# The second layer's feed-forward on halves in 16 bits: weights and inputs split in two, three partial products each, the second product two chunks behind

**Profile.** The page is one execution under the profiler, slowest core; times in us unless marked ns, Lnnn a source line. Parts: engine busy times, 40 slices in busy tenths (PEclk is TensorE's granted clock), DMA queues, the critical chain, the costliest instruction groups (busy, mean ns, idle before and its releaser), DMA issues. The chain is left out here.

```text
span 3335.6 us, 60159 instructions
## 1 busy us (share of the span) xinstructions
PE 2704.1 (81%) x23884; PEld 1584.7 (48%) x23884; DVE 2294.6 (69%) x5634; ACT 1462.4 (44%) x2396; POOL 862.3 (26%) x567
## 2 busy tenths in 40 slices
PE   1289979979879879879988997978787885988886
PEld 0145535535435435444543553545565762555554
DVE  3687877777877777778778787755654215578776
ACT  1546645655654654664674564433332011222221
POOL 1442242242342242233224123101111402111100
PEclk6699989989989989989998998998887897998998
DMA  3170071071063045027018007113100743012100
GB/s 87 49 205 2 20 215 27 2 220 41 2 181 80 2 131 129 2 76 184 2 35 222 6 7 197 27 36 115 32 20 13 247 151 107 26 38 70 38 7 19
DMA packets 152182, 256.01 MB, mean 77 GB/s; under 512 B 26687, under 2 KB 94936, under 8 KB 143320
## 3 DMA queue, kind: packets, MB, share of 16 engines
q1 hardware_dynamic: 148830, 243.77, 26.2%
q0 software_dynamic: 3072, 8.39, 0.8%
HBM read 156.34 MB, written 95.79 MB: 76 GB/s over the span
## 5 line engine op out<-in xcount | busy, mean ns | idle before, releaser
L825 ACT ACTIVATE eb<-bank,small 128x512 f32<-128x512 f32 x512 | 352.1, 688 | 671.6 <-DVE junk L874 671.3
L874 DVE TENSOR_SCALAR_CACHE_REDUCE junk<-bank 128x512 f16<-128x512 f32 x512 | 350.7, 685 | 218.0 <-PE bank L754 211.7
L754 PE MATMUL bank<-kT,qbd 128*32 128x512 f16 x6144 | 434.5, 389 | 5.0 <-ACT eb L825 4.9
L772 PE MATMUL bank<-feat,kron 128*128 128x512 f16 x1536 | 428.9, 389 | 0.0
L883 DVE SCALAR_TENSOR_TENSOR pb<-bank,eb 128x512 f32<-128x512 f32 x512 | 350.8, 685 | 44.5 <-issue 44.5
L784 PE MATMUL bank<-ident,pb 128*128 128x128 f32 x2048 | 316.6, 278 | 17.9 <-DVE pb L888 10.6
L888 DVE TENSOR_SCALAR pb<-pb,small 128x512 f32<-128x512 f32 x512 | 310.5, 606 | 17.9
L784 PEld LDWEIGHTS bank<-ident,pb 128*128 128x128 f32 x2048 | 257.2, 143 | 137.3 <-DVE pb L888 38.3
L837 ACT ACTIVATE ptT<-bank 128x512 f32<-128x512 f32 x512 | 304.4, 594 | 15.6 <-PE bank L784 15.6
L794 PE MATMUL bank<-ptT,vv 128*64 128x64 f32 x8192 | 266.9, 224 | 50.5 <-ACT ptT L837 50.5
L424 POOL TENSOR_SCALAR qbd<-qhl,cols 128x512 f16<-128x512 f16 x224 | 170.2, 777 | 492.9 <-PE bank L754 492.9
(11 more groups left out here) (288 smaller groups left out, 4565.9 us busy)
## 6 DMA issues: line engine op xcount, KB each, us to landing
feat_scratch<-stage SPq DMA_DIRECT2D x64, 1024.0 KB, 5.8
feat<-feat_scratch SPq DMA_DIRECT2D x64, 1024.0 KB, 10.6
stage<-in_boxT SPq DMA_DIRECT2D x32, 256.0 KB, 11.0
w1e<-in_w1T SPq DMA_DIRECT2D x8, 1024.0 KB, 6.0
w2e<-in_w SPq DMA_DIRECT2D x8, 1024.0 KB, 9.0
stage<-in_ctxT SPq DMA_DIRECT2D x8, 512.0 KB, 10.7
stage<-in_boxT SPq DMA_DIRECT2D x32, 128.0 KB, 12.4
xin<-in_xT SPq DMA_DIRECT2D x8, 512.0 KB, 14.5
```

Of the source, the lines that this page charges most:

```text
L754: last = pe.matmul(Sb[t % 2][32 * i:32 * i + 32, :], qbd[:, g, x, i, j, :], kT[:, y, 4 * g + i, :], start=(x == y), stop=(x == 1))
L772: last = pe.matmul(G, kron[:, x, HT * g:HT * (g + 1), :].rearrange("p h i -> p (h i)"), feat[:, q % SLOTS, j, y, :], start=False, stop=(x ...
L825: act.activation(eb[:, t % 2, :], Sb[t % 2][:, :], ACT.Exp, bias=small[:, t % 2, 3:4], scale=LOWER).then_inc(s["exp"])
L874: dve.tensor_scalar(junk[:, t % 2, :], Sb[t % 2][:, :], -LOWER, None, ALU.mult, ALU.min, accum_out=small[:, t % 2, 3:4]).then_inc(s["top"])
```

**Starting point.**

| | before |
|---|---|
| measured, median of three | 3341.82 us |
| the profiled execution's own time | 3337.44 us |
| its span in the trace | 3335.6 us |
| PE busy | 2704.1 us (81%) |
| DVE busy | 2294.6 us (69%) |
| ACT busy | 1462.4 us (44%) |
| POOL busy | 862.3 us (26%) |
| granted TensorE clock, mean | 0.906 |

**Reference program.**

```python
h = jnp.square(jax.nn.relu(jnp.einsum('bsd,fd->bsf', x, W_fc)))   # x layer-normed; W_fc 1024 x 256
y = jnp.einsum('bsf,df->bsd', h, W_proj)                          # W_proj 256 x 1024
def step(mem, _):
    reset = spike_fn(mem - THRESHOLD)
    mem_new = BETA * mem + y - reset * THRESHOLD
    spk = spike_fn(mem_new - THRESHOLD)
    return (mem_new, spk)
mem0 = jnp.zeros_like(y)
_, spks = jax.lax.scan(step, mem0, None, length=NUM_STEPS)
return jnp.sum(spks, axis=0) / NUM_STEPS
...
x = x + jnp.tanh(g_xattn[1]) * _L1_xattn_ref(_layernorm(x, axis=-1), ctx_1024, ctx_1024, ...)
x = x + jnp.tanh(g_ffn[1]) * _L1_ffn_ref(_layernorm(x, axis=-1), L1_ffn_W_fc, L1_ffn_W_proj)
```

**Patch.** The two weight matrices are loaded as f32 into a scratch tile in the self-attention stage and split there into a high and a low f16 half (two ScalarE copies and two VectorE subtractions of 128x2048), scaled by 8 and by 32. The transposed input `yT` gets a high half (the ScalarE copy that was there) and a low half (a new VectorE subtraction for each of two tiles). The hidden chunk is now: ReLU on ScalarE into `hr`, square on VectorE into `h32`, high half on ScalarE, low half on GpSimd; `hr` and `h32` have two buffers. Each product becomes three f16 products (high x high, high x low, low x high). The second product runs two chunks behind the first. GpSimd's fetch for the next batch and its bias addition, so far free to run ahead, are tied to steps 2 and 5.

```diff
-            wfc = sb(outer, "wfc", [P, C, FF])
-            wpr = sb(outer, "wpr", [P, FF // P, D])
+            wfc = sb(outer, "wfc", [P, 2, C, FF], F16)
+            wpr = sb(outer, "wpr", [P, 2, FF // P, D], F16)
...
                     for N in STEPS:
+                        if N == 4:
+                            act.wait_ge(m["ffn_in"], 32)
+                            for i, w in enumerate((wfc, wpr)):
+                                act.activation(w[:, 0, :, :].rearrange("p k n -> p (k n)"), ffn32[:, i, :], ACT.Copy,
+                                               scale=RAISE[("wfc", "wpr")[i]]).then_inc(m["ffn_hi"])
...
                     for N in STEPS:
+                        if N == 6:
+                            for i, w in enumerate((wfc, wpr)):
+                                dve.wait_ge(m["ffn_hi"], i + 1)
+                                dve.scalar_tensor_tensor(w[:, 1, :, :].rearrange("p k n -> p (k n)"), ffn32[:, i, :],
+                                                         RAISE[("wfc", "wpr")[i]],
+                                                         w[:, 0, :, :].rearrange("p k n -> p (k n)"), ALU.mult, ALU.subtract)
...
+                SPLIT = ((0, 0), (0, 1), (1, 0))
...
                 def project_pe(m, i):
-                    pe.wait_ge(l["h"], NF * m + i + 1)
+                    pe.wait_ge(l["h_hi"], NF * m + i + 1)
+                    pe.wait_ge(l["h_lo"], NF * m + i + 1)
...
                     for t in range(KT):
-                        last = pe.matmul(bank[2 + t // 2][:, t % 2 * D:(t % 2 + 1) * D], hb[:, i, t * P:(t + 1) * P],
-                                         wpr[:, i, :], start=False, stop=(i == NF - 1 and t % 2 == 1))
+                        for w, x in SPLIT:
+                            last = pe.matmul(bank[2 + t // 2][:, t % 2 * D:(t % 2 + 1) * D], hb[:, i, x, t * P:(t + 1) * P],
+                                             wpr[:, w, i, :], start=False, stop=(i == NF - 1 and t % 2 == 1 and w == 1))
...
-                        matmul(bank[i % 2][:, :], [(wfc[:, c, i * P:(i + 1) * P], yT[:, m % 2, c, :])
-                                                   for c in range(C)]).then_inc(l["f_mm"])
-                        if i:
-                            project_pe(m, i - 1)
+                        matmul(bank[i % 2][:, :], [(wfc[:, w, c, i * P:(i + 1) * P], yT[:, m % 2, x, c, :])
+                                                   for c in range(C) for w, x in SPLIT]).then_inc(l["f_mm"])
+                        if i >= 2:
+                            project_pe(m, i - 2)
                     if k == STEPS - 1:
+                        project_pe(m, NF - 2)
                         project_pe(m, NF - 1)
...
                 def ffn_act(m, k):
                     for i in FFN_AT.get(k, ()):
                         act.wait_ge(l["f_mm"], NF * m + i + 1)
+                        if NF * m + i >= 2:
+                            act.wait_ge(l["sq"], NF * m + i - 1)
+                        act.activation(hr[:, i % 2, :], bank[i % 2][:, :], ACT.Relu).then_inc(l["relu"])
+                        act.wait_ge(l["sq"], NF * m + i + 1)
                         if m:
                             act.wait_ge(l["pr_mm"], NF * (m - 1) + i + 1)
-                        act.activation(hb[:, i, :], bank[i % 2][:, :], ACT.Relu).then_inc(l["relu"])
+                        act.activation(hb[:, i, 0, :], h32[:, i % 2, :], ACT.Copy).then_inc(l["h_hi"])
...
+                def low_dve(n):
+                    for c in range(C):
+                        dve.wait_ge(l["yT"], C * n + c + 1)
+                        dve.tensor_tensor(yT[:, n % 2, 1, c, :], (Cb, Db)[c][:, :], yT[:, n % 2, 0, c, :],
+                                          ALU.subtract).then_inc(l["yT_lo"])
+
                 def ffn_dve(m, k):
                     for i in FFN_AT.get(k, ()):
                         dve.wait_ge(l["relu"], NF * m + i + 1)
-                        dve.tensor_tensor(hb[:, i, :], hb[:, i, :], hb[:, i, :], ALU.mult).then_inc(l["h"])
+                        if NF * m + i >= 2:
+                            dve.wait_ge(l["h_hi"], NF * m + i - 1)
+                            dve.wait_ge(l["h_lo"], NF * m + i - 1)
+                        dve.tensor_tensor(h32[:, i % 2, :], hr[:, i % 2, :], hr[:, i % 2, :], ALU.mult).then_inc(l["sq"])
...
                             if n < B:
                                 front_dve(n, k)
+                            if n < B and k == 11:
+                                low_dve(n)
...
+                def low_pool(m, k):
+                    for i in FFN_AT.get(k, ()):
+                        pool.wait_ge(l["h_hi"], NF * m + i + 1)
+                        pool.tensor_tensor(hb[:, i, 1, :], h32[:, i % 2, :], hb[:, i, 0, :], ALU.subtract).then_inc(l["h_lo"])
+
                 def layer1_pool():
                     fetch_pool(0)
-                    for n in range(B):
-                        if n + 1 < B:
+                    for n, k in product(range(B + 1), range(STEPS)):
+                        if k == 2 and n + 1 < B:
                             fetch_pool(n + 1)
-                        pool.wait_ge(l["xn"], 2 * KT * n + KT)
-                        pool.tensor_tensor(xb[:, n % 3, :, :], xb[:, n % 3, :, :],
-                                           blc[:, :].unsqueeze(1).to_broadcast([P, KT, D]), ALU.add).then_inc(l["xbl"])
+                        if k == 5 and n < B:
+                            pool.wait_ge(l["xn"], 2 * KT * n + KT)
+                            pool.tensor_tensor(xb[:, n % 3, :, :], xb[:, n % 3, :, :],
+                                               blc[:, :].unsqueeze(1).to_broadcast([P, KT, D]), ALU.add).then_inc(l["xbl"])
+                        if n:
+                            low_pool(n - 1, k)
```

More of the change, by code:

```diff
@@ L40 @@
 SLOTS = 3
-RAISE = {"wq": 16.0, "wk": 16.0, "wv": 64.0, "wo": 64.0}
+RAISE = {"wq": 16.0, "wk": 16.0, "wv": 64.0, "wo": 64.0, "wfc": 8.0, "wpr": 32.0}
 FREQ = tuple(100.0 * f / (2 * math.pi) for f in (1.0, WAVE ** -0.5))
@@ L1029, in build @@
                 bo_row = sb(ctx, "bo_row", [P, D])
+                ffn32 = sb(ctx, "ffn32", [P, 2, C * FF])
                 mask32 = sb(ctx, "mask32", [POS + 1, P + 2 * P])
@@ L1044, in build @@
                 smx = sb(ctx, "smx", [P, 2, 3, HM])
-                m = Signals(nc, ctx, "w_in late_in blank blanked stored ready x_in0 x_in1 x_in2 x_in3 stat0 aggr0 root0 z zb z_tr "
+                m = Signals(nc, ctx, "w_in ffn_in ffn_hi late_in blank blanked stored ready x_in0 x_in1 x_in2 x_in3 stat0 aggr0 root0 z zb z_tr "
                             "zT q_mm q_out k_out v_mm v S max exp rec prob p_tr pt pv ov wo_mm r stat1 aggr1 root1 norm scaled y y_tr "
@@ L1071, in mha_sp @@
                         sp.dma_start(dst[:, :], o(src).partition_broadcast(P)).then_inc(m["late_in"], 16)
-                    for dst, src in ((wfc, "wfcT"), (wpr, "wprT")):
-                        sp.dma_start(dst[:, :, :], o(src).rearrange("(c p) n -> p c n", p=P)).then_inc(m["late_in"], 16)
+                    for i, (src, k) in enumerate((("wfcT", C), ("wprT", FF // P))):
+                        sp.dma_start(ffn32[:, i, :].rearrange("p (k n) -> p k n", k=k),
+                                     o(src).rearrange("(k p) n -> p k n", p=P)).then_inc(m["ffn_in"], 16)
                     sp.dma_start(b12[:, :, :].rearrange("p e d -> p (e d)"),
@@ L1086, in mha_sp @@
                     sp.wait_ge(m["stored"], 16 * NTT)
-                    sp.wait_ge(m["late_in"], 96)
+                    sp.wait_ge(m["late_in"], 64)
                     sp.wait_ge(m["blanked"], 32)
@@ L1667, in build @@
                 zT = sb(ctx, "zT", [P, C, S])
-                yT = sb(ctx, "yT", [P, 2, C, S])
-                hb = sb(ctx, "hb", [P, NF, S])
+                yT = sb(ctx, "yT", [P, 2, 2, C, S], F16)
+                hr = sb(ctx, "hr", [P, 2, S])
+                h32 = sb(ctx, "h32", [P, 2, S])
+                hb = sb(ctx, "hb", [P, NF, 2, S], F16)
+                SPLIT = ((0, 0), (0, 1), (1, 0))
                 yy = sb(ctx, "yy", [P, 2, KT * D])
@@ L1687, in build @@
                             "aggr root yn yg xb xn xn_tr xT q_mm q1 dot shift S max top exp p_tr pT z_mm zT l_mm xbl rec "
-                            "x3 y_tr yT f_mm relu h pr_mm y spike spiked none", "l_", r)
+                            "x3 y_tr yT yT_lo f_mm relu sq h_hi h_lo pr_mm y spike spiked none", "l_", r)
                 A, Bk, Cb, Db = bank[4:8]
@@ L1699, in front_pe @@
                         if n:
-                            pe.wait_ge(l["yT"], C * n)
+                            pe.wait_ge(l["yT_lo"], C * n)
                             pe.wait_ge(l["x3"], KT * n)
@@ L1757, in ffn_pe @@
                         if i == 0:
-                            pe.wait_ge(l["yT"], C * (m + 1))
+                            pe.wait_ge(l["yT_lo"], C * (m + 1))
                         if NF * m + i >= 2:
```

(14 more changed lines are left out.)

**Outcome.** Change in run time: +0.56%.

The changed kernel takes 3354.63 us (median of 11, 3348.76 to 3372.91) against 3340.8 us for the kernel before on the same chips; the ratio is 1.0056 with a 95% interval of [1.0034, 1.0079]: slower by about 19 us, where 3328 was forecast and the range ended at 3347. The ratio is taken over all executions; the two medians alone are 13.8 us apart. One of the ten executions of the first experiment's kernel took 4034 us at a granted clock of 0.635 and is left out of its ratio, though not of its median. The profiled execution took 3358.99 us, its span is 3357.1 us. TensorE is busy for 2680.7 us (2704.1 before), VectorE for 2344.7 (2294.6), GpSimd for 951.2 (862.3); the mean granted clock is 0.894 (0.906).

The account below looks back on a forecast made before the run. VectorE was taken to bound about 25 us of a batch's 65, TensorE the rest. Net -10 us over seven batches, first batch +3, weights' split +6, last feed-forward about -7, stated as -8 to -18: 3328 us, range 3304 to 3347.

Parts of the forecast that it names:

- TensorE's work shrinks from 3.45 to about 2.6 us a chunk: Second layer's feed-forward: first product from 1.72 to 1.29 us, second from 1.73 to about 1.29, by f16 matmuls.
- a second product taken off the start: Start of TensorE's part: chunk 1's second product, run later, leaves it, saving 0.6 us of wait and 2.0 of work.
- GpSimd's subtractions slow VectorE by about 1 us a batch: Second layer's batches: GpSimd's subtractions may slow VectorE's instructions, costing about 1 us.
- GpSimd's addition in the fetch no longer slows VectorE's gain step: Gain step, 3.77 us beside 1.67 elsewhere, is freed in four of seven batches: -1.2 us a batch on average.
- VectorE's own part grows by 2.9 less 1.2 us: VectorE's part: two input low halves with the wait for ScalarE copies cost 2.9 us; the freed gain step returns 1.2.
- The weights' split: Splitting the weights, in a stage led by VectorE, costs about 6 us; the first batch adds 3.
- The last feed-forward gives back about 7 us: Last feed-forward, taken as bound by TensorE: gains 12 us at best, about 7 beside the spiking steps.
- The other side: ScalarE and VectorE, in tied fixed order, stall attention's evictions 3 us a batch more, about 3352 us; slower: 0.14.
- The terms add up to -8 to -18 us: Whole kernel: batches, first batch, weights' split and last feed-forward together change the time by -8 to -18 us.

Follow-up runs that it names:

- the first experiment: GpSimd's 64 subtractions for the hidden chunk's low half left out of the changed kernel, matmuls reading the high half instead: 3319.68 us, ratio 0.995 to the kernel before.

**Why the prediction was wrong.**

The main cause of the 19 us: GpSimd's instructions that read SBUF hold up VectorE's with two SBUF inputs until they have ended, and the change put 64 of them (91.8 us) and two moved additions a batch beside the squares, spiking steps and score maxima, where VectorE's lateness makes TensorE wait. With the low halves left out and the additions cut to 4 columns, all else kept, the kernel took 3319.5 us, ratio 0.9947 to the kernel before [0.9921, 0.9973], against 1.0056 with them: 36 us. A lower granted clock of TensorE goes with its longer waits (0.85 over 2870 to 3250 us, 0.90 with GpSimd's work gone); its share of the 36 us is open.

- **TensorE's work shrinks from 3.45 to about 2.6 us a chunk.** Right at full clock. A chunk's first product (six f16 matmuls) and its second (twelve half-width ones) take 1.30 us each in the trace, beside 1.72 and 1.73.
- **This, with a second product taken off the start, saves 6.1 us a batch in TensorE's part (from a batch's normed rows to its attention's last sum), 4 after a busier VectorE and a lower clock.** The mechanism was right: in the batch without spiking steps the stretch fell from 40.5 to 35.4 us, and with GpSimd's work gone it is 37.3 us in the six others, beside 41.2 before. In the changed kernel it is 43.1.
- **GpSimd's subtractions slow VectorE by about 1 us a batch.** This is the step that failed, a term mis-sized. TensorE's part is 43.1 us with GpSimd's work and 37.3 without its low halves and additions, 5.8 us a batch, 35 us over six batches, and the stretch behind the last attention sum is 71.1 beside 65.4 us. Of this the low halves' reads alone are 4.8 us a batch: with memsets in their place TensorE's part is 38.3. It was sized as a slowdown; the trace shows a hold to the end of the GpSimd instruction. The square of chunk 4 (the fifth of a batch's eight chunks of hidden features), bare 0.69 us, took 4.19, with 2.35 and 1.15 us of GpSimd beside it; a 128x1 subtraction, bare 0.16, took 1.51.
- **GpSimd's addition in the fetch no longer slows VectorE's gain step (the scaling of the experts' rows), -1.2 us a batch.** Right where it was (3.77 us became 1.66), but only half of the term: the addition did not vanish, it went to the square. With both additions cut to 4 columns the kernel took 3327.8 us, 26 us below the changed one. With the fetch at step 0 and the other addition at step 2, all work kept, it took 3336.8 us, ratio 1.0 [0.9978, 1.0022], 19 us below the changed one. That the addition had merely moved stood in the diff.
- **VectorE's own part grows by 2.9 less 1.2 us for the input's low halves.** Right: 170.9 us became 182.2 over seven batches, 1.6 a batch.
- **The weights' split costs about 6 and the first batch 3.** Not settled: the first attention sum comes at 2809.8 us beside 2808.8, but in the six variants of the changed kernel, which all split the weights, between 2798.4 and 2819.5.
- **The last feed-forward gives back about 7 us.** Wrong: 67.9 us became 71.1. Without GpSimd's low halves and full additions it is 65.4 us, so their hold is 5.7 us of the miss. But even that is a gain of 2.5 us and not of 7; why the other 4.5 us did not come is open.
- **The other side was seen as a stall of the attention by ScalarE's and VectorE's fixed order.** The order passes the hold on, but alone it costs nothing that shows: with relu, square and high half in the same order and GpSimd's low halves and full additions gone the kernel is 0.5% faster than before.
- **The terms add up to -8 to -18 us.** As written they give -10, +3, +6 and -7 to -12: -8 to -13. The miss doesn't hang on this.

The longer way from square to second product over GpSimd is not the main cost either. With each low half replaced by memsets of 1.4 us, which read no SBUF, the waits kept, the kernel took 3327.1 us, ratio 0.998 [0.9959, 1.0001], 25 us below the changed one. Nor did TensorE's work set the time alone: with one partial product instead of three, 110 us less of it at full clock, the kernel still took 3338.1 us, ratio 1.0009 [0.9986, 1.0031].

The Trainium skill, page "SBUF — State Buffer", section "Who interferes with whom", states that VectorE and GpSimd share a pair of ports as an exclusive lock: an instruction of VectorE with two SBUF inputs contends with a GpSimd instruction that reads SBUF, not with one that only writes it, and one with at most one SBUF input outside the two-port modes does not contend. The trace agrees on these three cases: a spiking step took 2.06 us beside 1.22 next to a subtraction, 1223 ns on average with the memsets, and the maximum that reads PSUM took 0.74 to 0.75 us with GpSimd's instructions beside it or not.

**What to carry to other kernels.**

Work moved to an idle GpSimd is not free where VectorE is on or near the path: count each GpSimd instruction that reads SBUF at its full length against the next VectorE instruction with two SBUF inputs, and look in the profile before for pairs that already show it (here the gain step at 3.77 us beside 1.67). When TensorE's share of a stretch is cut, ask which engine stands next, here VectorE, whose last spiking step ended at 3004.99 us in the kernel before, where the attention's sum began at 3004.91; what is taken from the first can be lost on the second. Where GpSimd's work has to stay, its place in the order is worth trying first: two step numbers gave 19 us here. And an edit that leaves work out can move other work: without the low halves GpSimd's additions, no longer held to their steps, ran elsewhere, and the 35 us gained were not the low halves' alone.

**What the runs showed of the hardware.**

- How long a held instruction takes is set by GpSimd's instruction and not by its own size: 128x1 elements took 1.51 us beside 0.16, and 128x4 integers with one SBUF input took 2.91 beside 0.17, both ending with an addition of GpSimd. The latter began 0.52 us ahead of the addition, during GpSimd's indirect transfer; what held it until the addition began is open. The Trainium skill, page "SBUF — State Buffer", section "Who interferes with whom", states that VectorE's `tensor_scalar`, which this instruction is, can enter the two-port modes and then contend with GpSimd, if its operands meet the conditions; no run here tells which mode it ran in.
- Who goes first: a low half issued while a spiking step ran took 1.41 us beside 1.15, and the next spiking step then took 2.06, so the waiting GpSimd got in between two VectorE instructions. That spiking step in turn ended (2985.37) ahead of GpSimd's next addition, which took 3.31 us beside 2.35. But the square at 4.19 us waited for two GpSimd instructions in a row, though by its start stamp it began 0.17 us ahead of the first; what decides this is open.
- The holds don't add up in the traces: from the first attention sum to the end, memsets for the low halves gave 34 us, the additions cut to 4 columns 30, and both sources of the hold gone 41. By the measured times (25, 26 and 36 us) this is within the noise.
- TensorE's granted clock over 2870 to 3250 us was 0.93 before, 0.85 after, 0.90 without GpSimd's work and 0.75 with one product instead of three: less work on an engine that waits went with a lower clock, and its remaining work got slower (3.70 to 6.00 us for one product of the attention).
